# A four-layer transformer stack on one core: turns, readers and norms moved in the instruction order

### What does this kernel compute?

```python
# layer 0: attention over heads, post-norms
attn = softmax(where(mask == 0, -1e20, Qh^T Kh / 8)); x = LN(attn Vh @ Wo + x)
x = LN(relu(x @ W1 + b1) @ W2 + b2 + x)
# layer 1: pre-norms, quantised attention, GEGLU
x = qattn(LN(x), LN(x)) + x; x = qattn(LN(x), ctx) + x
a, g = split(LN(x) @ ff_w1 + b); x = (a * gelu(g)) @ ff_w2 + b + x
# layer 2: post-norms
x = LN(x + attn(x, x, look_mask)); x = LN(x + attn(x, ctx, pad_mask))
x = LN(x + relu(x @ w1 + b1) @ w2 + b2)
# layer 3: pre-norms
x = x + attn(LN(x), ctx); x = x + attn(LN(x), LN(x), causal_mask)
x = x + gelu(LN(x) @ w1 + b1) @ w2 + b2
```

### Which lines change?

Layers 2 and 3 get one more spot between `tin` and its readers, in the chains ahead of the second attention and in the last chain, where all from `tin` on moves a spot later. At the two crossings where a layer with a post-norm meets a layer that starts with a norm (0 to 1 and 2 to 3), the next layer's norm and scale are now issued ahead of the old layer's `y2`, and its `tin` at `y2`'s spot; the counts that the waits use are shifted to fit. At the end of the kernel the last `y2` and `sum` of stream 0 leave the attention of stream 1 and are issued at spot 2 of stream 1's closing chain, with the two waits that guard the shared PSUM bank and `hid` moved. The rest of the diff, left out here, passes the shifted counts on in the same way for ScalarE, VectorE and GpSimd.

```diff
--- before.py
+++ after.py
@@ -109,7 +110,8 @@
 BEFORE = {k: [(k in FROM_ONE) + NG * sum(PER_PASS[k][:n]) for n in range(NL + 1)] for k in PER_PASS}
 
 
-EARLY_SPOT = {"k": 4, "v": 6, "q": 7, "keys": 8}
+EARLY_SPOT = {"k": 4, "v": 7, "q": 8, "keys": 9}
+FROM_TIN = ("bias", "k", "q", "v", "keys")
 
 
 def layer_plan(layer):
@@ -124,7 +126,7 @@
             spot += spots
         if kind in ("att", "local"):
             if layer >= 2 and plan:
-                chain = [(piece, EARLY_SPOT.get(piece, spot) if "early" in arg else spot + (piece == "tin"), a, m)
+                chain = [(piece, EARLY_SPOT[piece] if "early" in arg and piece in EARLY_SPOT else spot + (piece == "tin") + (piece in FROM_TIN), a, m)
                          for piece, spot, a, m in chain]
             plan += [chain, (kind, arg, dict(n))]
             chain, spot = [], 0
@@ -132,14 +134,14 @@
             n[e] += 1
     if layer >= 2:
         first = [piece for piece, _, _, _ in chain].index("tin")
-        chain[first] = (chain[first][0], chain[first][1] + 1) + chain[first][2:]
+        chain = chain[:first] + [(piece, spot + 1, a, m) for piece, spot, a, m in chain[first:]]
     return plan + [chain]
 
 
 PLAN = [layer_plan(layer) for layer in range(NL)]
 
 
-def join(layer, after, end, start):
+def join(layer, after, end, start, tail):
 
 
 
@@ -149,14 +151,12 @@
     kinds = [piece for piece, _, _, _ in first]
     if "stage" in kinds:
         at = {"ctx": spot_of["y"] + 2, "stage": y2 - 4}
-    elif STEPS[layer][-1][0] == "ffn":
+    else:
         at = {"ctx": spot_of["y"] + 2, "norm": y2 - 4, "scale": y2 - 3}
-    else:
-        y2 = last[-1][1] + 3
-        at = {"ctx": spot_of["y"] + 2, "norm": y2 - 3, "scale": y2 - 2}
     tin = [spot for piece, spot, _, _ in first if piece == "tin"][0]
     pieces = [(at.get(piece, y2 + spot - tin), start, piece, arg, n) for piece, spot, arg, n in first]
-    pieces += [(spot, end, piece, arg, n) for piece, spot, arg, n in last]
+    after_y2 = [piece for piece, _, _, _ in last].index("y2") + 2
+    pieces += [(spot, end if i < after_y2 else tail, piece, arg, n) for i, (piece, spot, arg, n) in enumerate(last)]
     return pieces
 
@@ -323,6 +323,10 @@
             n = PER_PASS[kind][layer]
             return g * n + (BEFORE[kind][layer] + k)
 
+        def use_shifted(shift, kind, layer, g, k):
+
+            return use(kind, layer, g, k + shift.get(kind, 0))
+
         def phase(kind, layer, g, mix, st):
 
             return use(kind + "_phase", layer, g, ST * mix + st)
@@ -383,7 +387,9 @@
                 return [(spot, emit_piece(layer, g, st), piece, arg, n) for piece, spot, arg, n in PLAN[layer][2 * number]]
 
             def joined(layer, g, after, st):
-                return join(layer, after[0], emit_piece(layer, g, st), emit_piece(*after, st))
+                crossed = PLAN[layer][-1][-1][0] == "post" and "norm" in [p[0] for p in PLAN[after[0]][0]]
+                return join(layer, after[0], emit_piece(layer, g, st), emit_piece(*after, st, {"norm": -1, "post": -1} if crossed else {}),
+                            emit_piece(layer, g, st, {"norm": 1, "tin": 1} if crossed else {}))
 
             def attend(layer, g, st, mix, pieces):
                 kind, arg, n = PLAN[layer][2 * mix + 1]
@@ -395,11 +401,14 @@
                 for m in range(n_mix):
                     if m:
                         attend(layer, g, 0, m, chain(layer, g, 1, m))
-                    attend(layer, g, 1, m, joined(layer, g, after, 0) if m == n_mix - 1 and after else chain(layer, g, 0, m + 1))
+                    pieces = joined(layer, g, after, 0) if m == n_mix - 1 and after else chain(layer, g, 0, m + 1)
+                    if m == n_mix - 1 and not after:
+                        pieces, left = pieces[:-2], pieces[-2:]
+                    attend(layer, g, 1, m, pieces)
                 if after:
                     attend(*after, 0, 0, joined(layer, g, after, 1))
                 else:
-                    together(None, 0, chain(layer, g, 1, n_mix), late)
+                    together(None, 0, [(2,) + p[1:] for p in left] + chain(layer, g, 1, n_mix), late)
 
             together(None, 0, chain(0, 0, 0, 0), late)
@@ -536,7 +546,7 @@
 
                         pe.wait_ge(q["hid_ready"], FC * use("ffn", layer, g, n["ffn"]))
                         if n["norm"]:
-                            pe.wait_ge(q["xn_ready"], G * use("norm", layer, g, n["norm"]))
+                            pe.wait_ge(q["xn_ready"], G * due("norm", layer, g, n["norm"]))
                             turned(other, xn[st]).then_inc(q["tin_ps"], 1)
                         else:
                             pe.wait_ge(q["xc_ready"], use("stage", layer, g, 0) + 1)
@@ -587,14 +597,13 @@
                             mm = product(other[:, j * D:(j + 1) * D], lambda k: cT[st][:, k, tok(j)], lambda k: w["Wv"][:, k, :], C)
                         mm.then_inc(q["lv_ps"], 1)
                     elif piece == "ot":
-                        if st == 1 and layer == NL - 1 and g == NG - 1 and n["out"] == PER_PASS["out"][layer] - 1:
-
-                            pe.wait_ge(c[0]["yadd_done"], G * BEFORE["yadd"][NL])
-
                         if "direct" not in arg:
                             pe.wait_ge(s["o_ready"], G * (phase("mix", layer, g, n["mix"] - 1, st) + 1))
                             turned(one, O[st]).then_inc(q["ot_ps"], 1)
                     elif piece == "y":
+                        if st == 1 and layer == NL - 1 and g == NG - 1 and n["out"] == PER_PASS["out"][layer] - 1:
+
+                            pe.wait_ge(c[0]["hid_ready"], FC * BEFORE["ffn"][NL])
                         if n["plain"]:
                             pe.wait_ge(s["quarter_out"], U // 2 * (phase("plain", layer, g, n["mix"] - 1, st) + 1))
                         elif "direct" in arg:
@@ -610,6 +619,9 @@
                         b = one if f % 2 == 0 else other
                         if f == 0:
                             pe.wait_ge(q["hT_ready"], C * use("tin", layer, g, n["tin"]))
+                            if layer == NL - 1 and g == NG - 1 and st == 1:
+
+                                pe.wait_ge(c[0]["yadd_done"], G * BEFORE["yadd"][NL])
                             if layer < NL - 1 or g < NG - 1:
 
@@ -904,9 +918,9 @@
                             dve.bn_aggr(meanvar[st][:, j, :], stats[st][:, j, :]).then_inc(q["moments_ready"], 1)
                     elif piece == "scale":
 
-                        dve.wait_ge(q["tin_ps"], use("tin", layer, g, n["tin"]))
-                        dve.wait_ge(q["post_done"], G * use("post", layer, g, n["post"]))
-                        dve.wait_ge(q["rstd_ready"], use("norm", layer, g, n["norm"]) + 1)
+                        dve.wait_ge(q["tin_ps"], due("tin", layer, g, n["tin"]))
+                        dve.wait_ge(q["post_done"], G * due("post", layer, g, n["post"]))
+                        dve.wait_ge(q["rstd_ready"], due("norm", layer, g, n["norm"]) + 1)
                         for j in range(G):
                             dve.tensor_scalar(xn[st][:, j, :].unsqueeze(1), x_of(g, st, j), meanvar[st][:, j, 0:1], rstd[st][:, j:j + 1],
```

More of the change, by code:

```diff
@@ L3 @@
 from contextlib import ExitStack
+from functools import partial
 FP32 = mybir.dt.float32
@@ L518, in product, with emit_piece @@
                 return mm
-            def emit_piece(layer, g, st):
+            def emit_piece(layer, g, st, shift={}):
                 q = c[st]
+                due = partial(use_shifted, shift)
                 w = weight[layer]
@@ L889, in emit @@
                     if piece == "norm":
-                        k = use("norm", layer, g, n["norm"])
+                        k = due("norm", layer, g, n["norm"])
                         if n["yadd"]:
@@ L1197, in emit @@
                         xs = x_all[:, seq(g, st):seq(g, st) + G, :]
-                        wait_apart(pool, q["xn_ready"], G * use("norm", layer, g, n["norm"]))
+                        wait_apart(pool, q["xn_ready"], G * due("norm", layer, g, n["norm"]))
                         pool.tensor_tensor(xs, xn[st][:, :, :], row(arg["g"]).unsqueeze(1).broadcast_to([P, G, D]), ALU.mult)\
@@ L1205, in emit @@
                         if n["norm"]:
-                            pool.wait_ge(q["xn_ready"], G * use("norm", layer, g, n["norm"]))
+                            pool.wait_ge(q["xn_ready"], G * due("norm", layer, g, n["norm"]))
                         else:
```

### What did one profiled run look like?

The page is one execution under the profiler, slowest core; times in us unless marked ns, Lnnn a source line. Parts: engine busy times, 40 slices in busy tenths (PEclk is TensorE's granted clock), DMA queues, the critical chain, the costliest instruction groups (busy, mean ns, idle before and its releaser), DMA issues.

```text
span 2225.1 us, 33925 instructions
## 1 busy us (share of the span) xinstructions
PE 1840.7 (83%) x12417; PEld 1367.6 (61%) x12417; DVE 1387.3 (62%) x2348; ACT 943.3 (42%) x2238; POOL 995.3 (45%) x1233
## 2 busy tenths in 40 slices
PE   4666667577887887887999998999977999999997
PEld 3555556455665665664776666666655676676765
DVE  5877778658668668658456575555833735546462
ACT  1111121224333333333546475554733646556562
POOL 5566666446436336346333453435532424332340
PEclk8888998778888887888999999999988999999999
DMA  7100000000100000000000200000000000000000
GB/s 219 72 5 5 5 10 5 5 1 5 50 31 6 6 1 6 5 1 6 6 1 6 81 6 6 1 6 6 6 6 1 6 6 1 25 6 1 11 2 10
DMA packets 31355, 35.87 MB, mean 16 GB/s; under 512 B 3196, under 2 KB 30040, under 8 KB 30808
## 3 DMA queue, kind: packets, MB, share of 16 engines
q1 hardware_dynamic: 31192, 33.70, 5.0%
HBM read 31.60 MB, written 2.10 MB: 15 GB/s over the span
## 4 chain that ended last, share of the span: by engine, by line
PE 48%; DVE 16%; ACT 6%; issue 5%; POOL 4%; DVEq 0%; POOLq 0%; ACTq 0%
PE ps L517 31%; PE ps L701 5%; PE ps L691 4%; PE ps L735 4%; ACT work L866 3%; DVE work L1051 2%; DVE O L1090 2%; DVE xn L911 2%; PE ps L528 2%; DVE rowmax L1055 2%; DVE rowmax L1057 1%; PE ps L716 1%; ACT hT L781 1%; DVE rowsum L1063 1%; DVE work L1059 1%
## 5 line engine op out<-in xcount | busy, mean ns | idle before, releaser
L517 PE MATMUL ps<-hT,w_slot 128*128 128x256 f32 x1856 | 466.1, 406 | 57.3 <-ACT hT L781 56.8
L517 PEld LDWEIGHTS ps<-hT,w_slot 128*128 128x128 f32 x1856 | 366.2, 203 | 128.4 <-ACT hT L781 65.0
L1175 POOL TENSOR_TENSOR work<-KT,own_head 128x512 f32<-128x512 f32 x256 | 260.8, 1046 | 277.1 <-ACT KT L793 215.5
L701 PEld LDWEIGHTS ps<-ident,work 128*128 128x128 f32 x1536 | 202.3, 154 | 191.8 <-issue 74.8
L866 ACT ACTIVATE work<-work,rowmax 128x128 f32<-128x128 f32 x768 | 244.9, 391 | 150.5 <-DVE rowmax L1055 149.2
L701 PE MATMUL ps<-ident,work 128*128 128x128 f32 x1536 | 266.5, 302 | 41.6 <-POOL work L1250 38.1
L691 PE MATMUL ps<-work,QT 128*128 128x512 f32 x512 | 266.7, 610 | 13.7 <-POOL work L1175 7.7
L1250 POOL TENSOR_SCALAR work<-work,winv 128x128 f32<-128x128 f32 x512 | 184.6, 382 | 199.9 <-DVE winv L1076 199.3
L517 PE MATMUL ps<-w_slot,hid 128*128 128x256 f32 x1024 | 226.9, 380 | 3.5 <-ACT hid L826 3.5
L928 DVE TENSOR_TENSOR x_all<-ps,x_all 128x512 f32<-128x512 f32 x80 | 55.1, 688 | 276.9 <-PE ps L517 261.5
L1090 DVE RECIPROCAL O<-ps 128x128 f32<-128x128 f32 x128 | 122.2, 955 | 163.5 <-PE ps L735 162.8
(11 more groups left out here) (120 smaller groups left out, 3088.5 us busy)
## 6 DMA issues: line engine op xcount, KB each, us to landing
ctx_in<-in_ctx SPq DMA_DIRECT2D x32, 256.0 KB, 2.7
w_slot<-in_L_xattn_W SPq DMA_DIRECT2D x2, 1024.0 KB, 6.1
w_slot<-in_L_xattn_ff_w SPq DMA_DIRECT2D x1, 2048.0 KB, 11.5
w_slot<-in_L_xattn_ffn_w SPq DMA_DIRECT2D x2, 1024.0 KB, 9.4
w_slot<-in_L_xattn_w SPq DMA_DIRECT2D x2, 1024.0 KB, 8.4
out<-x_all SPq DMA_DIRECT2D x8, 256.0 KB, 2.1
x_all<-in_x SPq DMA_DIRECT2D x1, 1536.0 KB, 11.4
pad<-in_mask_Bx1x1xS_fk SPq DMA_DIRECT2D x1, 1024.0 KB, 6.7
```

What stands on the lines that cost most here:

```text
L517: mm = pe.matmul(dst, lhsT(k), rhs(k), start=(k == 0), stop=(k == chunks - 1))
L701: mm = pe.transpose(bank(2 + u % 2)[:, tok(h)], prob[u % (NP if quant else NPF)][:, tok(h)], ident[:, :])
L1175: pool.tensor_tensor(KB[u % NK].rearrange("p (h k) -> p h k", h=HU), keys, own_head[:, e:HC:2].unsqueeze(2).broadcast_to([P, HU, S]), ALU. ...
```

### What were the times without the change?

| | us |
|---|---|
| median of three runs | 2229.37 |
| profiled execution, its own time | 2226.81 |
| span of its trace | 2225.1 |
| TensorE busy | 1840.7 (83%) |
| VectorE busy | 1387.3 (62%) |
| GpSimd busy | 995.3 (45%) |
| ScalarE busy | 943.3 (42%) |

### Faster or slower?

Faster: a run takes 2.9% less time than it did.

The kernel took 2165.11 us (median of 4 runs, 2164.18 to 2165.37) against 2229.73 us before (median of 4 runs; the 2229.37 above is that of three of them): ratio 0.9709, 95% interval 0.9693 to 0.9726. That is 64.6 us less, where 49 us were forecast, and just under the low end of the range (2166). The span of the trace fell from 2225.1 to 2162.5 us, by 62.6 us.

What follows compares the result with a forecast made beforehand. In layers 2 and 3 TensorE was taken to set the pace, so its waits count; 38 (crossings) + 10 (extra spot) + 3 (hid) - 2 (value product) = 49 us less, giving 2180 us, likely between 2166 and 2197.

Steps and rivals of the forecast that it cites:

- 38 us for the crossings: Crossings into layers 1 and 3: four xn waits, 39 us, and hT waits behind, 4 us more; 38 of 43 counted.
- 10 us for the extra spot: Layers 2 and 3: of about 36 us of hT waits, 10 us saved, as part only changes its name.
- 3 us for turns that waited for `hid`: Layers 2 and 3: 3 us of the 5.9 us hid wait saved, attention work now standing ahead of the turn.
- the crossing's two waits: Crossing into layer 3: TensorE's two waits for xn, about 9.3 us each, would go as norm and scale run under attention.
- The renaming: Last chains: part of the hT wait, 1.90 us at 2174.50, becomes a wait for an exponential ScalarE ends about then.
- The 2 us taken off for layer 3's value product: Layer 3: the value product now stands next to the new attention's scores, costing about 2 us.
- The crossing into layer 1: Between layers 0 and 1: xn waits of 14.1 and 6.4 us go, less some because VectorE is busy there.
- The closing chain: Kernel's end: the moved product saves 0 us of the 4.33 us xn wait, VectorE issuing its sum ahead of the norm.

Runs made afterwards that it cites:

- the first fillers: Kernel before, order unchanged, with 7 idle products ahead of feed-forward products in 14 last chains, 38 per stream at the crossing into layer 3: 2234.32 us against 2231.14 us.

### Why was the prediction wrong?

**The main cause of the outcome is idle time of TensorE that the new order removes, and, for about 30% of it, the granted clock that this idle time had cost.** With the two layer crossings changed alone the kernel was 40.2 us faster, with the extra spot between the turn of the normed rows and its readers alone 26.6 us, with the last feed-forward product moved into the closing chain alone not at all (ratio 1.0002); all together gave 64.6 us. Between the two traces 62.6 us went, 45.0 of them idle time and 17.6 busy time of TensorE for the same 12417 products.

**The step that failed: the sum had waits only.** It added up 38 us for the crossings, 10 us for the extra spot, 3 us for turns that waited for `hid`, the feed-forward's hidden values, and took off 2 us; each removed wait was priced at its own length and no product at a different speed. In layers 2 and 3 with the crossing between them TensorE is busy 21.0 us less after the change. The sum's 49 us of waits came out as 45.0 us less idle time over the whole trace; what it missed is the busy time. The granted clock shows where that comes from. The kernel before, five stretches: before the wait ahead of the feed-forward products of a last chain (the chain that ends a stream's layer), in that wait, on the products, in the wait of the crossing into layer 3, and behind it (busy time of TensorE is the second number behind the window, the granted clock the third from the end):

```profile
1604.00:1611.00 7.00, 6.95 (x89) 4.40 (x87) 6.80 (x15) 5.54 (x16) 3.75 (x5) 1.00 0.13 41
1611.00:1615.20 4.20, 2.26 (x18) 1.11 (x10) 4.05 (x7) 3.84 (x12) 3.01 (x3) 1.00 0.01 2
1615.20:1622.00 6.80, 6.75 (x52) 5.45 (x52) 0.00 (x0) 3.79 (x10) 0.00 (x0) 0.75 0.00 0
1634.00:1644.00 10.00, 0.86 (x32) 0.59 (x24) 5.18 (x15) 0.00 (x0) 4.34 (x6) 0.77 0.00 0
1644.00:1649.00 5.00, 3.72 (x10) 2.90 (x11) 0.03 (x1) 1.02 (x2) 1.26 (x1) 0.50 0.00 0
```

In the first stretch TensorE is busy nearly all the time, at 1.00 (2.4 GHz). Behind the stretch in which it is busy 2.26 of 4.20 us the clock is 0.75 in the mean, and behind the 9.3 us wait it is 0.50, the lower level of 1.2 GHz. So a wait of 1.9 us cost up to 1.7 us more in the products behind it (5.41 against 3.72). Of the sixteen last chains eleven had such a wait (1.9 to 2.4 us), and in ten of these the products took 5.13 us or more. From layer 2 on the trace before has 75 us at the clock of 0.50, the trace after 27 us. Work done at full clock in these 48 us would be over in half the time, so the clock alone gives 24 us at most, an estimate from these two sums; 21.0 us were measured. The Trainium skill, "TensorE: Matmul & The Clock Gate", section "Part 1: The HAM clock gate (the "warmup" mystery)", says that recent activity sets the share of clock pulses that reach the array, half or all of them. The trace agrees, with 1.00 and 0.50.

**That this is a cause and not a companion is shown by fillers.** With the old order and 4 idle products ahead of the first feed-forward product of 14 last chains, 20 in each of the two waits of the crossing into layer 3, the kernel was 15.4 us faster (2211.66 against 2227.07 us, ratio 0.9928, 0.9912 to 0.9945). No datum came earlier by its order. In the ten filled chains that had a long wait the products took 3.72 us; in the one long wait without a filler they still took 5.41.

**The idle part was sized about right.** From layer 2 on I had 18.6 us for the crossing's two waits, 2.2 us for the waits for `hT`, the turned rows, behind them, 10 us for the extra spot, 3 us for the waits for `hid`, less 2 us: 32 us. Measured idle time removed there is 29.7 us. That the extra spot would mostly rename its waits held: hT waits fell from 39.5 to 1.1 us, while waits for turned exponentials and for exponentials rose by 21.8 and 15.3 us. The renaming was forecast. Missed was that products can run at the higher clock behind two short waits where they did not behind one long one, as in five of the ten slow places: with the extra spot alone the trace from layer 2 on was 26.7 us shorter, 11.8 of it idle time, where the sum had 11 (10 + 3 - 2), and 14.9 busy time, where it had nothing. The 2 us taken off for layer 3's value product cannot be seen: with the extra spot only in the last chains the kernel was 25.4 us faster, within the intervals the same as with all of it.

**The crossing into layer 1** was sized about right: waits of 14.1 and 6.4 us with the two hT waits behind them are 22.7 us, the sum had about 17 of them since VectorE is busy there, and 15.6 us came of it. Most of the rest turned into a wait for VectorE. The kernel after, timeline there:

```profile
404.05 3.62 PE L526 MATMUL ps<-hT,w_slot 128*128 128x256 f32 x16
...
407.58 2.29 DVE L1035 TENSOR_REDUCE O<-work 128x128 f32<-128x2048 f32 x1 [2.58 <-POOL work L1250]
409.79 0.74 DVE L915 BATCH_NORM_STATS2 stats<-x_all 128x6 f32<-128x256 f32 x2
410.77 0.72 DVE L894 TENSOR_SCALAR KT<-ps,rdeltas 128x512 f32<-128x512 f32 x1
...
413.62 3.78 PE L526 MATMUL ps<-w_slot,hT 128*128 128x256 f32 x8 [5.96 <-DVE QKb L900]
```

TensorE has the keys and queries ready at 407.7 us, but VectorE, which quantises the keys (L894 to L900), has the end of layer 0's attention and the old layer's norm first, and the value product waits 5.96 us.

**The closing chain** was right. I said that the last `y2`, the second feed-forward product, moved in ahead of the closing turn would not fill the turn's wait for `xn`, the normed rows, as VectorE has the moved sum ahead of the closing norm. The kernel after, timeline:

```profile
2128.55 7.07 PE L526 MATMUL ps<-w_slot,hid 128*128 128x256 f32 x32
...
2135.72 0.69 DVE L942 TENSOR_TENSOR x_all<-ps,x_all 128x512 f32<-128x512 f32 x1 [6.16 <-PE ps L526]
2136.33 0.74 DVE L915 BATCH_NORM_STATS2 stats<-x_all 128x6 f32<-128x256 f32 x2
...
2139.62 1.09 PE L538 MATMUL ps<-ident,xn 128*128 128x128 f32 x4 [4.00 <-DVE xn L925]
```

The norm starts only when the moved sum is done, and the wait is still 4.00 us (4.33 before). The Trainium skill, "TensorE: Matmul & The Clock Gate", section "Architectural detail: the array is 16× 32×32, not 1× 128×128", calls VectorE strictly first in, first out; this order agrees, and moved alone the product gave a ratio of 1.0002. A sum issued behind the norm was not tried.

**Left open:** in the kernel after, five of the eleven last chains with two short waits still have slow products (4.51 to 5.27 us), at the same waits as the six that have not; what decides between them was not tested. Layer 1, which the change does not touch, was 2.3 us longer after. The traces of the six other runs are 0 to 4 us longer there as well, so I take it for scatter between executions, but its cause was not looked for.

### What carries over to other kernels?

On a TensorE-bound stretch, price a wait by its length plus the slower products behind it: compare the mean of the same product right behind waits with that in dense stretches, and read the granted clock there. Splitting a wait, or putting other products into it, can pay even where the total wait stays; here the split left five slow places of ten, and the fillers none where they stood. Before moving work into a gap, write down the order on every engine that ends the gap: one in-order engine with the moved piece ahead of the critical one can give back all of it, as here with 7 us of products moved to a wait of 4.33 us.

### What did the runs show of the hardware that I had not expected?

- One wait of 1.89 us in a stretch where TensorE was busy 2.26 of 4.20 us was followed by products at a mean clock of 0.75. Two waits of 0.99 and 0.72 us in a stretch where it was busy 3.80 of 5.60 us left it at 1.00. Two such waits in another pass, busy 3.79 of 5.60 us, were followed by 0.74. The kernel after, first the two windows where the clock stayed, then the two where it fell:

```profile
1589.40:1595.00 5.60, 3.80 (x50) 2.31 (x46) 4.86 (x11) 5.36 (x16) 1.91 (x4) 1.00 0.00 1
1595.00:1602.50 7.50, 7.50 (x40) 6.39 (x36) 2.15 (x4) 3.60 (x9) 1.86 (x2) 1.00 0.01 3
1851.00:1856.60 5.60, 3.79 (x45) 2.18 (x43) 4.52 (x10) 5.60 (x17) 0.64 (x2) 0.93 0.00 0
1856.67:1861.63 4.96, 4.96 (x22) 4.16 (x19) 1.89 (x4) 2.32 (x4) 2.72 (x3) 0.74 0.00 0
```

- A float32 product of 128x128 by 128x256 shows as two records and takes about 0.46 us at full clock (7 of them, 14 records, in 3.19 us), which is why the first fillers were twice too long.
